# The second expert layer in full fp32, its weights loaded in place

**Profiler page.** How to read it: one execution, slowest core, us unless ns; L and a number is a source line. 1 busy time by engine, 2 the same in 40 slices (tenths; PEclk the granted TensorE clock), 3 DMA queues, 4 the chain that set the end, 5 groups by cost and what they waited for, 6 DMA issues and landing times.

```text
span 590.3 us, 11965 instructions
## 1 busy us (share of the span) xinstructions
PE 457.9 (78%) x4093; PEld 359.6 (61%) x4094; DVE 368.1 (62%) x866; ACT 244.6 (41%) x428; POOL 142.8 (24%) x145
## 2 busy tenths in 40 slices
PE   1752587879988879988879986658669988998991
PEld 1541475657857758767758764436348767776771
DVE  7686495137762357752467738868657577767664
ACT  2513112434459724457734435322613532451530
POOL 8035775001121111211101234007200110220110
PEclk9965556989999999999999998865899999999997
DMA  8996759330121220132210061086770460352004
GB/s 241 183 47 189 191 153 106 117 91 10 39 97 55 58 69 16 38 103 60 63 45 20 22 192 36 5 208 200 213 152 8 126 153 15 103 138 51 17 17 147
DMA packets 74299, 55.91 MB, mean 95 GB/s; under 512 B 15085, under 2 KB 65656, under 8 KB 74248
## 3 DMA queue, kind: packets, MB, share of 16 engines
q1 hardware_dynamic: 70728, 47.95, 35.5%
q0 software_dynamic: 3520, 7.27, 4.2%
HBM read 32.98 MB, written 21.87 MB: 93 GB/s over the span
## 4 chain that ended last, share of the span: by engine, by line
PE 56%; DVE 22%; DMA 7%; SPq 6%; issue 6%; ACT 3%; POOL 1%; ACTq 0%; DVEq 0%; POOLq 0%
PE S L831 18%; PE XY L831 9%; PE M L831 7%; PE AT L1098 4%; DVE vm L1523 3%; PE HB L1086 2%; SPq L508 2%; PE HB L1090 2%; PE HB L1091 2%; PE HB L1087 2%; DMA wt<-ytok 2%; DVE cn L1523 2%; SPq L457 2%; PE XY L1078 1%; DMA qd<-trr 1%
## 5 line engine op out<-in xcount | busy, mean ns | idle before, releaser
L643 POOL DMA_INDIRECT ytok<-tr x62 | 59.2, 956 | 346.4 <-DVE tr L1546 346.4
L831 PE MATMUL S<-cb 128*128 128x320 bf16 (+2 forms) x448 | 111.5, 302 | 32.5 <-DVE mx L1497 7.7
L831 PE MATMUL S<-kst,qst 96*128 96x160 f32 (+2 forms) x384 | 85.3, 342 | 0.0
L831 PEld LDWEIGHTS S<-cb 128*128 128x128 bf16 x448 | 38.4, 105 | 67.6 <-issue 24.5
L831 PE MATMUL XY<-wt,trr 128*128 x496 | 69.3, 282 | 1.1 <-DVE trr L1533 1.0
L831 PEld LDWEIGHTS S<-kst,qst 96*128 96x128 f32 x384 | 66.3, 227 | 3.7
L831 PE MATMUL S<-qst,kst 98*128 98x320 f32 (+1 forms) x192 | 66.5, 434 | 0.0
L831 PEld LDWEIGHTS XY<-wt,trr 128*128 128x128 f32 x496 | 61.5, 190 | 3.2 <-issue 2.9
L831 PE MATMUL M<-pt,vm 128*32 128x160 f32 (+2 forms) x768 | 47.9, 317 | 16.0 <-DVE cn L1525 7.2
L1544 DVE TENSOR_SCALAR tr<-XY,tr 128x128 f32<-128x128 f32 x62 | 21.7, 350 | 61.5 <-PE XY L831 61.1
L1497 DVE TENSOR_REDUCE mx<-S 128x4 f32<-128x640 f32 x64 | 52.4, 820 | 7.2 <-PE S L831 6.9
(11 more groups left out here) (247 smaller groups left out, 849.9 us busy)
## 6 DMA issues: line engine op xcount, KB each, us to landing
qst<-qd SPq DMA_DIRECT2D x24, 256.0 KB
raw<-in_L_ffn_W SPq DMA_DIRECT2D x16, 256.0 KB, 4.9
raw<-in_L_ffn_w SPq DMA_DIRECT2D x16, 256.0 KB, 3.8
tr<-xbuf SPq DMA_DIRECT2D x62, 65.0 KB, 2.1
kst<-kd SPq DMA_DIRECT2D x24, 128.0 KB
qst<-qd SPq DMA_DIRECT2D x96, 32.0 KB
wt<-ytok SPq DMA_DIRECT2D x12, 256.0 KB, 4.6
xbuf<-trr SPq DMA_DIRECT2D x1, 2496.0 KB, 20.4
```

The source lines that it names most:

```text
L643: pool.indirect_dma_start(ytok[n], bass.IndirectOffsetOnAxis(ap=xrow[:, k, P:P + 1].bitcast(I32), axis=0), ys[:, t % YSLOT, :], None).then ...
L831: return mm_(o, w, x, start=start, stop=stop, skip_group_check=True)
```

**Starting point.**

| what | value |
|---|---|
| time, median of 3 runs | 591.68 us (586.9 to 594.14) |
| the profiled execution | 592.18 us, of it span 590.3 us |
| TensorE busy (matmul) | 457.9 us, 78% |
| TensorE weight loads | 359.6 us, 61% |
| VectorE busy | 368.1 us, 62% |
| ScalarE busy | 244.6 us, 41% |
| GpSimd busy | 142.8 us, 24% |
| chain that ended last | PE 56%, DVE 22%, DMA 7%, SPq 6%, issue 6%, ACT 3% |

**Computes.**

```python
# block 0: the 2 best of 8 experts for each token, gates by softmax
a = gelu(einsum('bseh,ehf->bsef', h, W1) + b1)       # 128 -> 512
y = einsum('bsef,efh->bseh', a, W2) + b2             # 512 -> 128
out = einsum('bseh,bse->bsh', y + x[:, :, None, :], gates)
# block 1: the single best expert
ye = relu(x @ w1[e] + b1[e]) @ w2[e] + b2[e]
out = out + where(expert_idx == e, ye * expert_w, 0)
```

**Change tried.** The hidden values are copied once, in fp32, and multiplied with the second weights in fp32; the rounded and low parts of both, and the operations that made them, are gone. The second weights are loaded straight into their own buffer `wt2`. The gate is one operation in place of two. The rows that come back have a buffer `ytr` of their own. The load of block 1's first experts waits for the last second product of block 0.

```diff
-EW = 4 * FF
+EW = 2 * FF
...
-        wt1 = wt[:].rearrange("p (e k v f) -> p e k v f", e=E, k=2, v=2)[:, :, 0]
-        wt2 = wt[:].rearrange("p (e k c v f) -> p e k c v f", e=E, k=2, c=FC, v=2)[:, :, 1]
-        raw2 = sb("raw", [P, 2, 2 * FF])
+        wt1 = wt[:].rearrange("p (e v f) -> p e v f", e=E, v=2)
+        wt2 = sb("wt2", [P, E * FF])
+        raw2 = sb("raw", [P, 2, FF])
...
+        ah = sb("ah", [P, 2, FF])
...
+        ytr = sb("ytr", [P, 2, TOK])
+        yt = [ytr[:, k, :].rearrange("p (t c) -> p t c", c=P) for k in range(2)]
...
 # SyncE: load_experts
-                    sp.dma_start(raw2[:, e % 2, 0:FF], w1[e]).then_inc(s.w_raw[e % 2], 16)
-                    sp.dma_start(raw2[:, e % 2, FF:].rearrange("p (c m) -> p c m", c=FC),
-                                 w2[e].rearrange("(c p) m -> p c m", p=P)).then_inc(s.w_raw[e % 2], 16)
+                    sp.dma_start(raw2[:, e % 2, :], w1[e]).then_inc(s.w_raw[e % 2], 16)
+                    sp.dma_start(wt2[:, e * FF:(e + 1) * FF].rearrange("p (c m) -> p c m", c=FC),
+                                 w2[e].rearrange("(c p) m -> p c m", p=P)).then_inc(s.w2_load, 16)
...
                 if n == 0:
+                    sp.wait_ge(l.w2_done, all_tiles(n))
                     load_experts(1, 0, 2)
...
 # GpSimd and VectorE: split_rest
-                    pool.tensor_tensor(wt2[:, e, :, 1, :], raw2[:, e % 2, FF:].rearrange("p (c f) -> p c f", c=FC),
-                                       f32(wt2[:, e, :, 0, :]), ALU.subtract).then_inc(s.w_lo, 1)
...
-                V.tensor_tensor(wt2[:, e, :, 1, :], raw2[:, e % 2, FF:].rearrange("p (c f) -> p c f", c=FC),
-                                f32(wt2[:, e, :, 0, :]), ALU.subtract).then_inc(s.w_lo, 1)
...
 # ScalarE: round_experts
-                    act.activation(wt2[:, e, :, 0, :], raw2[:, e % 2, FF:].rearrange("p (c f) -> p c f", c=FC), ACT.Copy).then_inc(s.w_hi, 1)
...
-                                elif e >= E - 2:
-                                    act.wait_ge(s.yt_last, 4)
...
 # TensorE: w2
                         for c in range(FC):
                             cs = slice(c * P, (c + 1) * P)
-                            at = w + 2 * FF + 2 * c * P
-                            acc_(YP, ah[:, t % 2, cs], wt[:, bass.ds(at, 2 * P)], start=(c == 0))
-                            acc_(YP[:, 0:P], al[:, t % 2, cs], wt[:, bass.ds(at, P)])
+                            acc_(YP, ah[:, t % 2, cs], wt2[:, bass.ds(w + c * P, P)], start=(c == 0))
...
                         pe.wait_ge(s.w_lo, E * (n + 1))
+                        pe.wait_ge(s.w2_load, 16 * E * (n + 1))
...
 # VectorE: hidden_rest and gate
-                    def hidden_rest(t):
-                        dve.wait_ge(l.hi_done, tile_count(n, it, t) + 1)
-                        V.tensor_tensor(al[:, t % 2, :], AT[:], f32(ah[:, t % 2, :]), ALU.subtract).then_inc(l.lo_done, 1)
...
-                        V.tensor_scalar(tx[:, 1, :], YP[:, P:], weight, None, ALU.mult).then_inc(l.y_part, 1)
-                        dve.wait_ge(l.y_part, tile_count(n, it, t) + 1)
-                        V.scalar_tensor_tensor(ys[:, t % YSLOT, :], YP[:, 0:P], weight, tx[:, 1, :], ALU.mult, ALU.add).then_inc(l.y_done, 1)
+                        V.tensor_scalar(ys[:, t % YSLOT, :], YP, weight, None, ALU.mult).then_inc(l.y_done, 1)
```

More of the change, by code:

```diff
@@ L104, in constants @@
     c[:, CF["slot0"]] = P * p
-    c[:E, CF["expert"]] = EW * e
+    c[:E, CF["expert"]] = FF * e
     b = np.zeros((P, CB_ALL), np.float32)
@@ L229, in cut @@
                 at += b * w
+        ah = sb("ah", [P, 2, FF])
         a, tx, ys, xrow = cut(tr, (2, FF), (2, P), (YSLOT, P), (NSLOT, ROW))
-        ah, al, xh, xl = cut(trr, (2, FF), (2, FF), (2, P), (2, P))
+        xh, xl = cut(trr[:, 4 * FF:], (2, P), (2, P))
         by_row = lambda t: t[:, 0:NT * ROW].rearrange("p (t c) -> p t c", c=ROW)
@@ L236, in build @@
         xs = ((by_row(pt[:, TOK:]), by_row(tr)), (by_row(tr),))
-        yt = [f32(wt[:, (E - 2 + k) * EW:(E - 1 + k) * EW]).rearrange("p (t c) -> p t c", c=P) for k in range(2)]
+        ytr = sb("ytr", [P, 2, TOK])
+        yt = [ytr[:, k, :].rearrange("p (t c) -> p t c", c=P) for k in range(2)]
         zeros = f32(trr[:, 0:P])
@@ L301, in build @@
         XY = ctx.enter_context(nc.psum_tensor("XY", [P, 512], F32))
-        XT, YP = XY[:, 0:P], XY[:, P:3 * P]
+        XT, YP = XY[:, 0:P], XY[:, P:2 * P]
         HB = ctx.enter_context(nc.psum_tensor("HB", [P, 512], F32))
@@ L326, in build @@
         upT = gbt[:].rearrange("p i t -> p (i t)")[:, 0:2 * DL1]
-        lgt = (stage[0:E, 4096:4096 + TOK], pt[0:E, 0:TOK])
+        lgt = (ytr[0:E, 0, :], pt[0:E, 0:TOK])
         s = Names()
@@ L344, in build @@
         s.xs2, s.rows, s.residual = sem("rows_copied"), sem("rows_made"), sem("residual")
-        s.w_raw, s.w_hi, s.w_lo = [sem("w_raw0"), sem("w_raw1")], sem("w_hi"), sem("w_lo")
+        s.w_raw, s.w_hi, s.w_lo, s.w2_load = [sem("w_raw0"), sem("w_raw1")], sem("w_hi"), sem("w_lo"), sem("w2_loaded")
         s.b_load, s.b_split = sem("bias_loaded"), sem("bias_split")
@@ L353, in layer_sems @@
             names = ("m_full m_free a_done max_done mneg_hi mneg_done b_done exp_done rden_done "
-                     "xt_done x_t x_hi xsplit_done w1_done gelu_done at_done hi_done lo_done w2_done y_part y_done scatter_go").split()
+                     "xt_done x_t x_hi xsplit_done w1_done gelu_done at_done at_copied w2_done y_done scatter_go").split()
             l = Names()
@@ L357, in layer_sems @@
              l.exp_done, l.rden_done, l.xt_done, l.x_t, l.x_hi, l.xsplit_done, l.w1_done,
-             l.gelu_done, l.at_done, l.hi_done, l.lo_done, l.w2_done, l.y_part, l.y_done, l.scatter_go) = (sem(f"l{n}_{k}") for k in names)
+             l.gelu_done, l.at_done, l.at_copied, l.w2_done, l.y_done, l.scatter_go) = (sem(f"l{n}_{k}") for k in names)
             l.scattered = [sem(f"l{n}_scattered{k}") for k in range(2)]
@@ L618, in split_rest @@
                     pool.wait_ge(s.w_hi, E * n + e + 1)
-                    pool.tensor_tensor(wt1[:, e, 1, :], raw2[:, e % 2, 0:FF], f32(wt1[:, e, 0, :]), ALU.subtract)
-                    pool.tensor_tensor(wt2[:, e, :, 1, :], raw2[:, e % 2, FF:].rearrange("p (c f) -> p c f", c=FC),
-                                       f32(wt2[:, e, :, 0, :]), ALU.subtract).then_inc(s.w_lo, 1)
+                    pool.tensor_tensor(wt1[:, e, 1, :], raw2[:, e % 2, :], f32(wt1[:, e, 0, :]), ALU.subtract).then_inc(s.w_lo, 1)
             split_rest(0, 0, 4)
@@ L680, in round_experts @@
                 for e in range(first, end):
-                    act.wait_ge(s.w_raw[e % 2], 32 * (4 * n + e // 2 + 1))
-                    act.activation(wt1[:, e, 0, :], raw2[:, e % 2, 0:FF], ACT.Copy)
-                    act.activation(wt2[:, e, :, 0, :], raw2[:, e % 2, FF:].rearrange("p (c f) -> p c f", c=FC), ACT.Copy).then_inc(s.w_hi, 1)
+                    act.wait_ge(s.w_raw[e % 2], 16 * (4 * n + e // 2 + 1))
+                    act.activation(wt1[:, e, 0, :], raw2[:, e % 2, :], ACT.Copy).then_inc(s.w_hi, 1)
             act.wait_ge(s.vec_ps, 1)
@@ L727, in _ @@
                     sqrt_sd(3, LATE)
-                credits(act, n, l.gelu_done, l.hi_done, l.x_t, l.x_hi)
+                credits(act, n, l.gelu_done, l.at_copied, l.x_t, l.x_hi)
                 def pair(it, tiles):
@@ L765, in round_hidden @@
                         act.wait_ge(l.w2_done, buffer_count(n, it, t))
-                        act.activation(ah[:, t % 2, :], AT[:], ACT.Copy).then_inc(l.hi_done, 1)
+                        act.activation(ah[:, t % 2, :], AT[:], ACT.Copy).then_inc(l.at_copied, 1)
                     def exponentials(b, u):
@@ L1070, in weights_at @@
                         e = T * it + t - T
-                        return pe.value_load(eid[0:1, bass.ds(e, 1)], min_val=0, max_val=EW * (E - 1))
+                        return pe.value_load(eid[0:1, bass.ds(e, 1)], min_val=0, max_val=FF * (E - 1))
                     def turn_rows(t):
@@ L1085, in w1 @@
                         pe.wait_ge(l.gelu_done, g)
-                        mm_(HB[:], xh[:, t % 2, :], wt[:, bass.ds(w, FF)], start=True, stop=False)
-                        mm_(HB[:], xh[:, t % 2, :], wt[:, bass.ds(w + FF, FF)], start=False, stop=False)
+                        mm_(HB[:], xh[:, t % 2, :], wt[:, bass.ds(w * 2, FF)], start=True, stop=False)
+                        mm_(HB[:], xh[:, t % 2, :], wt[:, bass.ds(w * 2 + FF, FF)], start=False, stop=False)
                         if t + 1 < tiles:
                             turn_rows(t + 1)
-                        mm_(HB[:], xl[:, t % 2, :], wt[:, bass.ds(w, FF)], start=False, stop=False)
+                        mm_(HB[:], xl[:, t % 2, :], wt[:, bass.ds(w * 2, FF)], start=False, stop=False)
                         mm_(HB[:], hot[:, bass.ds(T * it + t - T, 1)].broadcast_to([P, P]), bsp[:, 0:FF], start=False, stop=True).then_inc(l.w1_done, 1)
```

(18 more changed lines are left out.)

**Predicted.** TensorE was taken to bound the expert tiles; DMA, GpSimd and VectorE took turns in the opening pairs. +8 - 9 - 7.8 - 1.5 = -10 us, taken as -8.7 for opening losses, gave 583 us, range 573 to 594.

**After the run.** Faster: a run takes 4.3% less time than it did.

The kernel after took 566.25 us (median of four executions, 563.5 to 571.09) against 592.16 us for the kernel before on the same chip: a ratio of 0.9571, with a 95% interval of 0.9523 to 0.9618, 25.9 us less. The profiled execution of after took 571.09 us, span 569.1 us, so the two profiles differ by 21.2 us. Comparisons leave out a few disturbed executions of the experiments, among them the profiled one of the kernel with the second gate operation and the register load moved ahead.

What follows compares the result with a forecast made beforehand.

Steps and rivals of the forecast that it cites:

- The fp32 second product: Second product of the 62 expert tiles: 0.13 us a tile dearer, 8 us in all, nearly all on the chain.
- The VectorE work of a tile: Tile stretches: losing the subtraction and one gate operation saves 64 us of busy time, about 9 us on the chain.
- The splitting and raw loads of half the size: Opening pairs: no splitting of second weights, 7.8 us off the chain; raw loads of half the size may give 1.5.
- The separate buffer for returned rows: Moved buffer: frees two experts' rounding from a wait that the chain doesn't show; no gain in the sum.
- The slower case: TensorE's next work fills the gaps, opening stays load-bound: only the dearer product remains, 600 us; slower by over 2%: 0.07.

**Why the prediction was wrong.**

The main cause of the 25.9 us (592.16 us before, 566.25 after) is the gate operation that went: with this one 0.35 us operation of VectorE put back, and nothing else, the kernel took 580.5 us in place of 566.25. The gate's end frees the buffer of the second product, TensorE turns the next rows into that buffer, and TensorE's sequencer, which reads the engine's instructions and issues them, loaded the next expert's number into a register and issued the next attention step only behind that. The shorter gate lets the sequencer through sooner. With the operation put back but the register load placed behind the attention step, 572.4 us were measured. The second cause is the splitting of the second weights in the two openings: put back alone, 576.96 us.

Point by point:

- **The fp32 second product was to cost 8 us more (0.13 us a tile). This step failed: it cost nothing.** The chain gives eight instructions and the bias 0.94 us before and 0.95 after, and with all other removed work put back the kernel took 588.15 us against 590.39, so product and buffers together gained 2.2. The step took the pace from a lone pair of fp32 products: four starts that came after 1.5 us of idle time, up to the start of another kind of instruction (0.55 us). In a row of eight the starts take 0.89 us, 0.22 a product. The Trainium skill, page "FP8 and Floating Point Precision", section "TensorE Precision Notes", says that true FP32 makes four passes through the array. As an estimate from it and from the chain of after, where a bf16 product of 512 columns takes 0.23 us, four fp32 products of 128 columns would take four times that, 0.92 us; the trace's 0.89 us agrees with that.
- **The VectorE work of a tile was to be worth the 9 us that stood on the chain. This step failed too: it was worth 16.** With both operations put back the kernel took 582.3 us. The step also weighed the operations by their busy time, where the 0.68 us subtraction comes first: that one alone cost 2 us when put back (568.35), which is within the noise, the 0.35 us gate operation 14.3 (580.5). An operation's own share of the chain misses what its end releases: ahead of the next attention step the chain of before has, in some tiles, 0.15 to 0.21 us of "issue" (TensorE waits for nothing that the profile shows), and then a step of 0.86 us in place of 0.68, both booked to TensorE. In all, the first nine tile steps of a long pair take 39.25 us before, 39.30 with only the gate operation put back, and 34.99 after. That TensorE waited for the subtraction is not the reason: a kernel where nothing waited for it took 583.32 us, no less than with the wait (582.3).
- **The splitting and raw loads of half the size were to be worth 9.3 us. The splitting put back alone cost 10.7.** The chain of before gave the size here. The loads did not get smaller: after has as many, of 256 KB each, and only sends half of them to another buffer, so the 1.5 us set down for them had no ground. In the profiles the first tile pair starts 9.6 us earlier in after; the splitting explains 4.5 of these. In before's profile one load of weights (the third expert's first matrix) held SyncE's queue for 8.30 us, in after's 4.78, and with the splitting put back 2.49; that lies in the remaining 5 us, and what sets its length was not isolated.
- **The separate buffer for returned rows was to bring nothing that the chain shows.** Nothing was measured against that: with all work put back, the buffers and the product together are worth 0 to 4.5 us.
- **The sum.** The two groups of removed work overlap: 21.9 us together, not 26.7. With the 2.2 us left that is 24.1 of the 25.9 measured; the other 1.8 are the difference between the two medians of before (592.16 beside after, 590.39 beside these runs). The forecast of 583 us charged 8 us that were not due and gave VectorE's tile work 9 in place of 16; both errors point the same way, so the time fell below the range. The slower case, in which only a dearer product remains, did not come, because the product was not dearer.

What is shown and what is argued: that the gate operation costs about 14 us, and that the place of the register load alone returns some of it, is measured: 8.1 us of 14.3, or 6.0 of 16.0 by the ratios to before on each chip, with intervals that still touch. In the profiles 9.0 us of the cost lie in the first layer's tiles (210.1 us with the operation, 201.1 without) and none in the second layer's (132.3 and 132.4); with the load moved behind the step the first layer's take 201.2. That the load stands in line behind the wait for the gate is in the trace: with the operation back the gate ends at 229.35 us, the sequencer passes the wait at 229.4, the register load takes it from 229.7 to 230.3, and the step starts at 230.49, 1.14 us behind the gate's end; with the load moved it is 0.83. The Trainium skill, page "Perfetto Trace Analysis", section "Sequencer Loop", says that a sequencer reads one instruction after the other, puts engine instructions into a queue and carries out control instructions itself. The order of wait, load and step in the trace agrees with that. The load moved to the other side, ahead of the first product, in the kernel before shortened the same nine tile steps from 39.25 to 34.88 us, yet the kernel took 589.18 us against 592.87: part of that was lost one step later and part to a granted clock of 0.69 at the end of the pairs. Where the rest of the gate's cost lies, 6 to 10 us, stays open; with the load moved, both gate operations themselves still stand on the chain in 16 of the first layer's 39 tiles (10.2 us), where after has one in 3 (1.1 us), but no run separates this.

**What to carry to other kernels.**

A register load on the sequencer that stands behind a semaphore wait was late with that wait here, and so was the step that follows it; look for a short "issue" ahead of the same step in tile after tile, and for that step being longer than its unbroken kin, and place the load behind work that is already queued. Weigh an operation by what its end releases and not by its length: here 0.35 us a tile was worth 14 us and 0.68 us a tile at most a few. And read the pace of a product from a long unbroken row of its kind, not from two of them after an idle engine.

**What the runs showed of the hardware.**

An fp32 product of four 128x128x128 pieces (0.89 us by its starts) took no longer than the fp32r form with low parts that it replaced (0.97 us).

With the second gate operation put back, a register load on TensorE's sequencer took about 0.6 us (229.7 to 230.3), half of it the load itself (0.30 us).

The granted clock of TensorE took part of the gain back in the profiled execution of after. Columns as in the windows above; after, at the end of its first long tile pair:

```profile
195.00:200.00 5.00, 2.55 (x53) 2.03 (x41) 2.44 (x3) 0.00 (x0) 0.26 (x1) 0.98 0.46 101
200.00:205.00 5.00, 4.66 (x16) 3.82 (x18) 1.54 (x3) 1.46 (x4) 0.70 (x1) 0.50 0.11 30
```

Before, at the same place of its own first pair:

```profile
210.00:215.00 5.00, 2.41 (x35) 1.90 (x26) 2.79 (x4) 0.12 (x1) 0.60 (x1) 1.00 0.27 66
215.00:220.52 5.52, 4.27 (x23) 2.82 (x22) 2.99 (x11) 3.30 (x6) 0.36 (x1) 1.00 0.09 24
```

In both TensorE stands about half idle while VectorE normalises; in after it then runs the next 5 us at a granted clock of 0.50, the 1.2 GHz level, and in before it stays at the 2.4 GHz level. The stages of after with clocks of 0.96, 0.98 and 0.97 lost at most 0.04 x 83.94 + 0.02 x 81.22 + 0.03 x 132.42 = 9 us, an estimate that holds if TensorE set the pace in all of it. After's two executions with a mean clock of 0.903 took 563.5 and 563.68 us, those with 0.894 and 0.891 571.09 and 568.82. So the stage lengths of after's profile are on the long side, and the 8.2 us of its first three pairs and the zero of the second layer's tiles understate the gain (in the second layer's tiles by little: with the subtraction alone put back they took 131.4 us at a clock of 1.00); that fits the difference between 21.2 us of the profiles and 25.9 of the medians, but no run was made to show it.
